# Layer 3's causal convolution as two 128-row matmuls in place of four 64-row ones

**Profile.** The page is one execution under the profiler, slowest core; times in us unless marked ns, Lnnn a source line. Parts: engine busy times, 40 slices in busy tenths (PEclk is TensorE's granted clock), DMA queues, the critical chain, the costliest instruction groups (busy, mean ns, idle before and its releaser), DMA issues.

```text
span 1929.0 us, 25047 instructions
## 1 busy us (share of the span) xinstructions
PE 1466.0 (76%) x9086; PEld 918.1 (48%) x9086; DVE 1000.3 (52%) x2871; ACT 693.6 (36%) x1592; POOL 333.7 (17%) x440
## 2 busy tenths in 40 slices
PE   4799838698663577778778888972981688999995
PEld 3476636587662433433343444521550354564463
DVE  5543474233555667766555466531325542562367
ACT  2255314343210234354523444570431212442242
POOL 0121344311553100000021000033004000230142
PEclk9789968799886679788967899985995756998897
DMA  9000000110003000000100000001100000000000
GB/s 329 5 1 1 1 0 28 58 45 20 26 25 154 8 1 1 1 1 1 45 13 21 19 15 12 9 24 33 32 21 22 1 0 1 1 1 0 1 1 22
DMA packets 44856, 48.28 MB, mean 25 GB/s; under 512 B 3776, under 2 KB 40896, under 8 KB 43456
## 3 DMA queue, kind: packets, MB, share of 16 engines
q1 hardware_dynamic: 38528, 37.22, 5.7%
q0 software_dynamic: 4096, 8.40, 1.4%
q10 hardware_dynamic: 2112, 1.05, 0.2%
HBM read 30.14 MB, written 16.52 MB: 24 GB/s over the span
## 4 chain that ended last, share of the span: by engine, by line
PE 44%; DVE 17%; ACT 6%; issue 3%; POOL 2%; DMA 0%; POOLq 0%; ACTq 0%; DVEq 0%
PE banks L334 38%; PE banks L338 4%; DVE weights L2371 3%; ACT arena L2449 1%; DVE arena L2055 1%; PE banks L2294 1%; ACT arena L1984 1%; POOL sorted L1615 1%; ACT weights L2301 1%; POOL xn L1632 1%; DVE arena L1836 1%; DVE arena L1839 1%; ACT arena L1820 1%; ACT weights L2449 0%; DVE s L2830 0%
## 5 line engine op out<-in xcount | busy, mean ns | idle before, releaser
L334 PE MATMUL banks<-arena 128*32 128x128 f32 (+6 forms) x3538 | 439.7, 324 | 51.8 <-POOL arena L1388 25.7
L334 PE MATMUL banks<-weights 51*128 51x256 bf16 (+15 forms) x1908 | 431.6, 406 | 29.1 <-ACT arena L1987 7.4
L334 PEld LDWEIGHTS banks<-arena 128*128 128x128 f32 (+3 forms) x3538 | 325.3, 181 | 140.2 <-issue 92.1
L334 PEld LDWEIGHTS banks<-weights 128*128 128x128 f32 (+6 forms) x1908 | 203.7, 159 | 232.2 <-issue 169.0
L2371 DVE TENSOR_REDUCE weights<-banks 128x1 f32<-128x512 f32 (+5 forms) x344 | 184.0, 594 | 36.6 <-PE banks L334 36.2
L334 PE MATMUL banks<-arena,weights 128*32 128x512 f32 (+10 forms) x762 | 160.0, 545 | 48.5 <-DVE arena L926 9.5
L334 PE MATMUL banks<-xnT,weights 128*128 128x512 f32 (+3 forms) x344 | 181.0, 662 | 0.9 <-DVE weights L2792 0.9
L338 PE MATMUL banks<-weights,arena 128*128 128x128 f32 (+1 forms) x684 | 130.7, 302 | 67.0 <-DVE arena L2244 16.5
L334 PE MATMUL banks<-weights,arena 128*128 128x128 f32 (+2 forms) x1032 | 152.3, 302 | 15.5 <-ACT arena L890 3.6
L334 PEld LDWEIGHTS banks<-weights,arena 128*128 128x128 f32 (+1 forms) x1032 | 115.4, 177 | 65.7 <-issue 31.0
L338 PEld LDWEIGHTS banks<-weights,arena 128*128 128x128 f32 (+1 forms) x684 | 86.4, 154 | 100.3 <-issue 42.9
(11 more groups left out here) (382 smaller groups left out, 1839.9 us busy)
## 6 DMA issues: line engine op xcount, KB each, us to landing
arena<-w_in SPq DMA_DIRECT2D x2, 2048.0 KB, 9.4
sorted<-s SPq DMA_DIRECT2D x2, 1472.0 KB, 21.2
results<-arena SPq DMA_DIRECT2D x46, 64.0 KB, 1.5
sorted<-s SPq DMA_DIRECT2D x1, 2560.0 KB, 26.2
arena<-sorted SPq DMA_DIRECT2D x5, 512.0 KB, 4.3
results<-arena SPq DMA_DIRECT2D x20, 128.0 KB, 1.8
xnT<-sorted SPq DMA_DIRECT2D x10, 256.0 KB, 2.8
weights<-w_in SPq DMA_DIRECT2D x1, 2148.5 KB, 14.6
```

The costliest lines, as they stand in the source:

```text
L334: return k.pe.e.matmul(out, lhsT, rhs, start=start, stop=stop, skip_group_check=True)
```

**Starting point.**

| what | value |
|---|---|
| time, median of 3 runs | 1929.88 us (1929.13 to 1932.72) |
| the profiled execution's own time | 1930.32 us |
| its span | 1929.0 us |
| PE busy in the span | 1466.0 us (76%) |
| DVE busy | 1000.3 us (52%) |
| ACT busy | 693.6 us (36%) |
| PE on the chain that ended last | 44% |

**Task.**

```python
xn = _rmsnorm(x, norm_w)
x_f, x_b = xn[..., :64], xn[..., 64:]
out_f = _mamba2(x_f, ...)                       # forward
out_b = flip(_mamba2(flip(x_b, 1), ...), 1)     # backward
out = concatenate([out_f, out_b], -1) @ op_w.T + op_b
return x + out

def _mamba2(u, in_w, conv_w, conv_b, ...):      # u: [b, l, 64]
    zxbcdt = u @ in_w.T                         # z 128, xBC 384, dt 2
    xp = pad(xBC, ((0, 0), (3, 0), (0, 0)))
    conv = conv_b + sum(xp[:, k:k + l, :] * conv_w[:, k] for k in range(4))
    xBC = silu(conv)                            # then the scan, gate, norm, out projection
```

**Change tried.** The tokens of each direction are laid out in a buffer of its own with 128 rows: rows 0 to 63 and rows 64 to 127 hold the same 64 features, one copy shifted by one token, with zero columns at the ends of each batch. A matmul over 128 rows then sums two taps, and a group takes two matmuls, always over all 512 columns. The folded weights are arranged to match (two taps one above the other). In the preparation each tile is scaled into 256 columns (each half twice) and transposed twice, and each block of 512 tokens is evicted in four pieces of 64 rows instead of one of 128. The weight load holds 385 columns more.

```diff
@@ pe_mamba, conv
+        if m.pairs:
+            for pair in range(2):
+                w = m.wc[:, pair * m.NCH * P + ch * P:pair * m.NCH * P + (ch + 1) * P]
+                lo = m.column(c0) + (2 * pair if m.back else -2 * pair)
+                mm = matmul(k, bank, w, m.xT[:, lo:lo + BLK], start=(pair == 0), stop=(pair == 1))
+            mm.then_inc(*m.pe.up("in", nb, ch))
+            return
         for s in range(4):
@@ prepare3_room
-    R.sq, R.rs, R.tmp, R.xT = a.f32(NT), a.f32(NT), a.f32(NT), a.f32(NT * P)
-    R.x, R.junk = [a.f32(P) for _ in range(2)], [a.f32(P) for _ in range(2)]
+    R.sq, R.rs, R.tmp = a.f32(NT), a.f32(NT), a.f32(NT)
+    R.xT = [a.f32(2 + NBATCH * PAIRED) for _ in range(2)]
+    R.x, R.junk = [a.f32(2 * P) for _ in range(2)], [a.f32(P) for _ in range(2)]
@@ pe_prepare3
-        bank = k.banks.take(pe, (m.name, "xT", i), m.act, "xT", i)
+        banks = [k.banks.take(pe, (m.name, "xT", i, d), m.act, "xT", i) for d in range(2)]
...
-            turn(k, bank[:, QUARTERS[q]], R.x[t % 2]).then_inc(*m.pe.up("x_turned", t))
+            for d in range(2):
+                mm = turn(k, banks[d][:, QUARTERS[q]], R.x[t % 2][:, d * P:(d + 1) * P])
+            mm.then_inc(*m.pe.up("x_turned", t))
@@ act_prepare3
-        act.e.activation(R.xT[:, i * BLK:(i + 1) * BLK], k.banks.see((m.name, "xT", i)), ACT.Copy,
-                         scale=weight(k, "m3_nw")).then_inc(*m.act.up("xT", i))
+        act.wait_ge(*m.dve.at("zeros"))
+        at = paired_column(i * BLK)
+        for d in range(2):
+            for rows, lo in ((slice(0, 64), at), (slice(64, P), at - 1 if d else at + 1)):
+                ins = act.e.activation(R.xT[d][rows, lo:lo + BLK], k.banks.see((m.name, "xT", i, d))[rows, :], ACT.Copy,
+                                       scale=weight(k, "m3_nw", rows)[:, d:d + 1])
+        ins.then_inc(*m.act.up("xT", i))
@@ dve_prepare3
+    for v in R.xT:
+        for n in range(NBATCH):
+            at = 2 + n * PAIRED
+            dve.e.memset(v[:, at - 2:at + 1], 0.0)
+            ins = dve.e.memset(v[:, at + TPB * P - 1:at + TPB * P + 2], 0.0)
+    ins.then_inc(*m.dve.up("zeros"))
...
-            dve.e.tensor_scalar(R.x[t % 2], k.xn[:, t, :], R.rs[:, t:t + 1], None, ALU.mult).then_inc(*m.dve.up("x", t))
+            halves = k.xn[:, t, :].rearrange("p (d c) -> p d c", d=2).unsqueeze(2).to_broadcast([P, 2, 2, 64])
+            dve.e.tensor_scalar(R.x[t % 2].rearrange("p (d n c) -> p d n c", d=2, n=2), halves, R.rs[:, t:t + 1], None,
+                                ALU.mult).then_inc(*m.dve.up("x", t))
```

More of the change, by code:

```diff
@@ L64, in layout @@
     k.end(2)
-    for name, cols in (("m3_nw", 1), ("m3_zdt", 130), ("m3_xbc", 384), ("m3_wc", 4 * 384),
+    for name, cols in (("m3_nw", 2), ("m3_zdt", 130), ("m3_xbc", 768), ("m3_wc", 4 * 384),
                        ("m3_cbf", 3), ("m3_cbb", 3), ("m3_dtbf", 2), ("m3_dtbb", 2), ("m3_alogf", 2),
@@ L753, in head @@
         for t in sorted(m.tiles):
-            mm = matmul(k, bank[:, (t - m.lo) * H:(t - m.lo + 1) * H], m.xT[m.rows, t * P:(t + 1) * P], m.zdt[:, DI:DI + H])
+            mm = matmul(k, bank[:, (t - m.lo) * H:(t - m.lo + 1) * H], m.tokens(t), m.zdt[:, DI:DI + H])
         mm.then_inc(*m.pe.up("dt"))
@@ L783, in front @@
         bank = k.banks.take(pe, (m.name, "z", c), m.dve, "sz", c)
-        matmul(k, bank[:, 0:DI], m.xT[m.rows, t * P:(t + 1) * P], m.zdt[:, 0:DI]).then_inc(*m.pe.up("z", c))
+        matmul(k, bank[:, 0:DI], m.tokens(t), m.zdt[:, 0:DI]).then_inc(*m.pe.up("z", c))
         yield 1
@@ L1049, in mixer0_plan @@
     m = mamba_plan(k, "mixer%d" % batch, 0, batch, 4, slice(0, P), False)
+    m.pairs, m.tokens = False, lambda t: k.xnT[:, t * P:(t + 1) * P]
     m.xT, m.input_ready = k.xnT, lambda line: all_xnT(k, line, 0, (2 * batch, 2 * batch + 1))
@@ L2729, in pool_layer2, with paired_column @@
     ended(k, k.pool, 2)
+PAIRED = TPB * P + 4
+def paired_column(token):
+    batch = token // (TPB * P)
+    return 2 + batch * PAIRED + token - batch * TPB * P
 def prepare3_room(k):
@@ L2806, in direction_plan, with tokens @@
     n = "fb"[d]
-    m.d, m.xT = d, R.xT
+    m.d, m.xT, m.pairs, m.column = d, R.xT[d], True, paired_column
+    def tokens(t):
+        lo = paired_column(t * P) - d
+        return m.xT[rows, lo:lo + P]
+    m.tokens = tokens
     def input_ready(line):
@@ L2813, in direction_plan @@
     m.input_ready = input_ready
-    m.zdt, m.wc = weight(k, "m3_zdt", rows), weight(k, "m3_wc", rows)
+    m.zdt, m.wc = weight(k, "m3_zdt", rows), weight(k, "m3_wc")[:, d * 768:(d + 1) * 768]
     m.folded = k.norm[3].dve.at("folded")
@@ L2972, in dve_layer3 @@
                                      weight(k, "f3_down")[:, 8 * P:9 * P]))
-    dve_fold_taps(k.dve, k.norm[3].dve, weight(k, "m3_wc"), weight(k, "m3_xbc"))
+    for d in range(2):
+        half = slice(d * 768, (d + 1) * 768)
+        taps, w = split(weight(k, "m3_wc")[:, half], 2), weight(k, "m3_xbc")[:, d * 384:(d + 1) * 384]
+        folded = k.dve.e.scalar_tensor_tensor(taps, taps, 0.5, again(w, 2), ALU.mult, ALU.mult)
+    folded.then_inc(*k.norm[3].dve.up("folded"))
     dve_layernorm(k, 3, L.norm)
@@ L3188, in weights @@
     w["f2_w3"] = chunks(a["L2_ffn_W3"].reshape(4096, P))
-    w["m3_nw"] = a["L3_attn_norm_w"].reshape(P, 1)
+    halves = [a["L3_attn_norm_w"][0:64], a["L3_attn_norm_w"][64:P]]
+    w["m3_nw"] = np.stack([np.concatenate([v, v]) for v in halves], axis=1)
     both = np.concatenate([a["L3_attn_f_in_w"].T, a["L3_attn_b_in_w"].T], axis=0)
     w["m3_zdt"] = np.concatenate([both[:, 0:128], both[:, 512:514]], axis=1)
-    w["m3_xbc"] = both[:, 128:512]
-    taps = [every(a[f"L3_attn_{d}_conv_w"].T) for d in "fb"]
-    w["m3_wc"] = np.concatenate([taps[0][0:64], taps[1][64:128]], axis=0)
+    w["m3_xbc"] = np.concatenate([np.concatenate([v[:, 128:512]] * 2, axis=0) for v in (both[0:64], both[64:P])], axis=1)
+    taps = [a[f"L3_attn_{d}_conv_w"].T.reshape(4, 384) for d in "fb"]
+    w["m3_wc"] = np.concatenate([np.repeat(v[[3 - s, 2 - s]], 64, axis=0) for v in taps for s in (0, 2)], axis=1)
     for d in "fb":
```

**Outcome.** Faster: a run takes 3.1% less time than it did.

The changed kernel takes 1870.44 us (median of 4 runs, 1868.97 to 1875.47) against 1931.3 us before (median of 4 runs, 1929.13 to 1933.06), a ratio of 0.969 with a 95% interval of 0.9668 to 0.9712: 60.9 us less. Its profiled execution spans 1867.7 us.

What follows compares the result with a forecast made beforehand. The prediction took TensorE to bound the last layer where its convolutions run. Its terms, -43 for halved matmuls, +6 for preparation and -13 for the clock, summed to -50 us: 1880 us, between 1856 and 1904.

Steps and rivals of the forecast that it cites:

- TensorE bounds these stretches: Last layer's convolutions: TensorE busy 97.56 of 106.49 us and 94.12 of 100.00 us in two windows holding nearly all.
- A 128-row matmul costs no more than a 64-row one: TensorE matmuls of 512 columns: 128 rows were taken to cost no more than 64, 682 against 767 ns mean.
- Halving the matmuls saves 65 us of TensorE time, of which a third comes back as waits, 43 us net: Last layer's convolutions: 192 records become 96, saving about 65 us; an estimated third returns as waits, some 43 us left.
- The clock gives back 13 us: Low-clock stretches: if 128-row work keeps the clock up, other matmuls there shorten, 13 us of a possible 30.
- The preparation costs 6 us on the path: Preparation: four-piece evictions by ScalarE and twice the columns written by VectorE, partly hidden behind the router, add 6 us.
- The way to end slower: Convolution time turns wholly into waits, clock sinks, preparation's transposes and evictions stand in full: about 1940 us; slower 0.03.

**Why the forecast of a gain held, and which terms were off.**

**The main cause.** The kernel got 60.9 us faster because TensorE, which bounds the last layer's convolutions, issues half the matmuls (40 us) and because its clock is higher now that they span 128 rows (23 us), less some 2 us for the dearer preparation (0.4 to 9 by the interval). With the new preparation and four 64-row matmuls a group the kernel took 1933.97 us; two of 64 rows 1893.92; four of 128 rows 1911.10; two of 128 rows, which is the change, 1870.44.

**TensorE bounds these stretches: right.** Between ScalarE's fifth and 27th feed-forward step in the last layer, which hold all convolutions, the window was 288.78 us long before and 220.53 after, and TensorE was busy for 268.87 and 199.21 of it. The first line is of the kernel before, the second of the changed one; after the length come the busy times of PE (TensorE's matmuls), PEld (its weight loads), DVE (VectorE), ACT (ScalarE) and POOL (GpSimd), then the clock:

```profile
1540.03:1828.81 288.78, 268.87 (x967) 152.32 (x966) 126.18 (x382) 85.47 (x230) 41.08 (x96) 0.80 0.00 1
```

```profile
1546.91:1767.44 220.53, 199.21 (x871) 122.87 (x871) 125.29 (x378) 84.85 (x230) 41.28 (x96) 0.91 0.00 1
```

**A 128-row matmul costs no more than a 64-row one: right.** The forecast read this off two means, 682 and 767 ns, each over records at both clocks. At one clock it holds: eight records of 512 columns took 3.70 us with 64 rows and 3.60 us with 128 at the high clock. The Trainium skill, in "TensorE: Matmul & The Clock Gate", section "Why this matters for your kernels", says that a single matmul over 32 rows takes the same time as one over 128; the trace agrees for 64 rows.

**Halving the matmuls saves 65 us of TensorE time, of which a third comes back as waits, 43 us net: the net came out near, by luck, since both steps to it failed.** The count alone was worth 40.1 us with 64 rows and 40.7 with 128. The gross was too high: at equal rows the convolution's records kept TensorE busy for 43.3 us less (102.7 and 59.4 us with 64 rows) and 43.7 us less (92.5 and 48.8 us with 128 rows). In these lines, four of 64 rows and two, then four of 128 and two, the busy time stands behind the count:

```profile
L334 PE MATMUL banks<-weights 64*128 64x512 f32 x192 | 102.7, 686 | 0.0
L334 PE MATMUL banks<-weights 64*128 64x512 f32 x96 | 59.4, 759 | 0.0
L334 PE MATMUL banks<-weights 128*128 128x512 f32 x192 | 92.5, 632 | 0.0
L334 PE MATMUL banks<-weights 128*128 128x512 f32 x96 | 48.8, 643 | 0.0
```

The forecast took the records of the first blocks of 512 tokens at 0.85 us each, as mostly at the low clock. In the kernel before they took 0.55 us each (52.4 us for 96, overlaps counted once), near the 0.53 of the second blocks (51.2 us): in either only 32 of the 96 lasted over 0.8 us.

And hardly anything came back as waits: TensorE's idle time in the window above went from 19.9 us (288.78 - 268.87) to 21.3 (220.53 - 199.21), and with the count alone changed it did not grow, as these windows show, four of 64 rows and then two: 20.3 us became 16.8.

```profile
1547.37:1828.67 281.30, 260.98 (x967) 145.95 (x966) 125.88 (x382) 85.44 (x229) 41.27 (x96) 0.87 0.00 1
```

```profile
1549.05:1798.46 249.41, 232.58 (x871) 134.88 (x871) 124.89 (x378) 85.56 (x229) 40.78 (x96) 0.79 0.00 1
```

In these two profiles the clock sank from 0.87 to 0.79. That is not shown to be the count's doing: the first profile is one of the faster of ten runs, the second the slowest of four, and by the medians the saving with 64 rows is as large as with 128.

**The clock gives back 13 us: right in kind, too small.** Rows alone, at an equal count, gave 22.9 us (four matmuls) and 23.5 us (two). In the second convolution stretch the changed kernel's clock was 0.99 where it had been 0.83, so the feed-forward and projection matmuls there ran at the high clock too; their 128x512 records fell from 708 to 649 ns in the mean between the fifth and the 27th step. The forecast counted only these other matmuls; some 10 us were the convolution's own records, which fell from 102.7 to 92.5 us with four a group and from 59.4 to 48.8 with two. The clock did not stay up, either: the profiles show five stretches at the low clock with four of 64 rows and five with four of 128, which added up to 75 and 31 us. This term explains most of the 11 us by which the forecast of 50 us fell short: 10 us more from the clock and 4 less for the preparation, against 3 less from the count.

**The preparation costs 6 us on the path: the size held up to the first step, and end to end it stays open.** The first feed-forward step comes 54.34 us after the layer's start instead of 47.60, because VectorE writes 256 columns a tile (0.78 us for two tiles, 0.48 before) and ScalarE evicts a block in four pieces (2.77 us for 0.69). End to end the new preparation with the old count and rows cost 2.3 us, with an interval of 0.4 to 9, which holds the 6 us as well.

**The way to end slower did not come about.** It had the saving turn into waits, the clock sink as TensorE paused more, and the preparation stand in full on the path. The first two failed: idle time rose by 1.4 us, and the clock over the convolutions rose from 0.80 to 0.91. Of the third, 6.7 us showed up to the first step.

In the first convolution stretch TensorE's largest wait is for VectorE's product of a scan's time steps and decay (L933), which follows its softplus chain: 7.4 us. It was as large before, where the same product stands in the first and third line (L926), 8.8 us in sum. The waits of TensorE between 1519 and 1624 us in the changed kernel (total us, times, longest), then those between 1518 and 1653 us in the kernel before:

```profile
PE banks L334 <- DVE arena L933: 7.4, 3, 3.2
PE banks L338 <- DVE arena L955: 4.1, 2, 2.4
```

```profile
PE banks L334 <- DVE arena L926: 5.2, 3, 1.8
PE banks L338 <- DVE arena L948: 3.7, 2, 2.4
PE banks L334 <- DVE weights L926: 3.6, 1, 3.6
```

**What to carry to other kernels.**

A sum of matmuls over 64 rows that run one after another on a busy TensorE is worth stacking into 128 rows: each of them costs what a full one does, and here half the count gave 40 us for some 2 us (0.4 to 9) of extra layout work. Look at the granted clock of the stretch as well as at the count: a stretch full of 64-row work at a low clock can gain a second time, here 23 us, and a kernel that issues the wide matmul twice tells the two gains apart. One profile shows one course of the clock, and runs of one kernel spread over up to 17 us here, so compare medians of several runs. Waits that TensorE seems to cover need not surface: before counting them, see whether the other engines' work in that stretch is near its length; here VectorE was busy for 125 us of the 221 that were left.

**What the runs showed of the hardware.**

TensorE without a pause can stay at 1.2 GHz for long: in the kernel before it was busy for all of two 12 us windows, among short matmuls, 64-row convolutions and, in the first, four 128-row feed-forward records, at a granted clock of 0.50, which is that level (length, busy time and records, clock):

```profile
1554.00:1566.00 12.00, 12.00 (x21) 0.50 0.00 0
1570.00:1582.00 12.00, 12.00 (x31) 0.50 0.00 0
```

The clock fell after a pause, as here where VectorE held TensorE up shortly before 1759.5 us, and stayed low through the 64-row records that followed:

```profile
1754.00:1758.00 4.00, 4.00 (x16) 1.00 0.00 0
1758.00:1762.00 4.00, 2.52 (x7) 0.67 0.00 0
1762.00:1766.00 4.00, 4.00 (x6) 0.50 0.00 0
1766.00:1770.00 4.00, 4.00 (x10) 0.50 0.00 0
```

With 128-row convolutions the clock fell after such a pause too and was back sooner. In the kernel before, TensorE paused for 1.48 us ahead of 1759.49 us, and the clock stayed low for 17 us; in the kernel with four matmuls of 128 rows it paused for 1.68 us ahead of 1756.21 us, and the low clock lasted 3.4 us. Not every pause of that length was followed by a fall: the changed kernel paused for 1.68 us ahead of 1725.79 us, and the kernel with four matmuls of 64 rows in the new layout for 1.48 us ahead of 1764.52 us, and the clock stayed at 1.00. What decides between the two stays open.

Two more things had not been expected: in the same stretch, four 64-row matmuls a group gave a clock of 0.83 in one kernel's profile and 0.91 in another's, and rows and count turned out to add, within the spread of the runs (22.9 and 23.5 us; 40.1 and 40.7 us).
